# Five edits around one pass of a linear-attention and ternary feed-forward kernel: wout through DRAM, residual on VectorE, other slots for quantising, sums from a diagonal, two rows' exps together

## The chip, the cores and the metric

The kernel runs on the 8 NeuronCores of one Trainium2 chip, in two dies of four cores (0 to 3, 4 to 7). Every core does the whole computation for its own batch element and they do not exchange data. The metric is the device time in microseconds of the slowest core.

## The reference

The input x is 8 x 4096 x 1024 in float32; each core has one 4096 x 1024 block. Cut to what matters:

```python
n = layernorm(x)                       # first layer norm
a = layernorm(n) * ln_g + ln_b
h = silu(a @ W_hidden + b_hidden); v, gate = h[:, :2048], h[:, 2048:]
qk = silu(a @ W_qk + b_qk)
q, k = qk * gamma0 + beta0, qk * gamma1 + beta1
sim = einsum('id,iD->dD', q, k) / 4096          # 2048 x 2048
s = sum(softmax(sim, axis=-1), axis=-1)         # one number per row
x = x + ((v * s * gate) @ W_out + b_out + n)
y = layernorm(x)
x = x + gelu(y @ ternary(W1).T + b1) @ ternary(W2).T + b2
# ternary(w) = clip(round(w / mean(|w|)), -1, 1)
```

## The kernel before

Each of the five engines has its own program, written out by hand in order, and all waits are semaphores. SyncE (SP) issues nearly all DMAs in program order, so a wait in SP's program holds everything behind it; GpSimd (POOL) issues the DMAs that cast float32 to bf16. The stages are these.

1. Normalising and the qk product (to about 256 us). qk for all 4096 rows stays in SBUF as bf16. POOL adds up the column sums of qk over tiles into ssum, 128 partitions x 2048 (L454), while TensorE (PE) multiplies.
2. The Gram matrix qk^T qk in 16 rows of 128 (L624). Row r uses PSUM banks 0 to 3 for even r and 4 to 7 for odd r. ScalarE (ACT) copies the part right of the diagonal out (raw, L798), VectorE (DVE) evicts the whole row with a factor (evict_row, L940), and the parts left of the diagonal are transposed from the copies (mirror, L629). With the offsets beta, sim also needs the column sums S of qk in two forms: along the free axis on all partitions (ones^T ssum, L663, read by DVE into gsb, L932), and one value per partition and block (ssum^T ones, 16 matmuls of one column, L645, read into gam, L972). L663 stands behind row 0, in banks 4 to 7, L645 within row 1 in bank 4. Each row then goes through post (L945, L950, and the maximum L955) on DVE, exp (L803) on ACT with its sum, recip on DVE, rowsum (L808) on ACT. Rows are kept in three slots (simrow), the last in a fourth. The absolute values of W1 and W2 for the ternary scale are summed on ACT in between (wabs, L816).
3. Attention products, eight groups g of 512 tokens. A group has 32 hidden tiles u (L679, 8 matmuls each, five PSUM banks in turn); ACT takes v and gate with silu (L835), two tiles for one jj = u // 2, DVE makes A[jj] = v * s * gate (make_A, L1005). Then come eight blocks of the output product (L697), 16 matmuls each, in three banks; its first block reads A[0] to A[15] in order and waits for each. DVE adds the product to the residual (add_residual, L1041), takes the statistics (L1021, L1024), and norms into ybf (L1033); POOL raises to the power (power3) and adds fb2 (add_fb2, L523). POOL makes the residual from x: x * a1 + c1 (L511), then + b_out (L514), into one of six buffers xr. In groups 1 to 7, DVE also quantises ten of the 64 weight chunks for a group at jj from QFIRST on (quantize, L1013 and L1016), from two buffers qin; SP stores each chunk and loads the one after next. In group 0 the rows 13 to 15 of sim still go through post, exp, recip and rowsum between the tiles; make_A(0, jj) waits for the sum of row jj.
4. The feed-forward products (L712, L728) with the ternary weights, again in eight groups.

wout (16 tiles) is loaded from float32 by POOL with a cast, behind the 32 loads of whid, of which a load from the ninth on waits for the one eight before (L503). SP's order around this is: g1b, b1b, nTr(0); wabs; then, after row 15 of the Gram matrix, boutb, x 4 and 5, two qin; after post of row 15, x 0 to 3 and fb2b; then group by group. At the start of group g it loads the next nTr, stores the last y and x1 of the group before, loads four x, and then handles the chunks. In group 7 it loads the first feed-forward weights (w1s) when all A and all residuals are done (L373 to L377).

## Time and profile before

| | |
|---|---|
| median of 3 runs | 2086.91 us (2085.35 to 2087.02) |
| profiled execution, time of the slowest core | 2082.39 us |
| its span, first to last instruction | 2080.6 us (core 6); fastest core 2069.4 us |
| busy on core 6: PE, DVE, ACT, POOL | 98%, 35%, 33%, 21% of the span |
| mean granted TensorE clock | 0.996 to 0.999 of full speed |

A timeline row gives the start in us, the duration, the engine, the line of the kernel and the operation, output and inputs by the program's names, and how often it occurs; in brackets stands the idle time of the engine ahead of it and what ended that. Merged rows of matmuls can lack some of them in their count. The granted clock of 1.00 is 2.4 GHz and 0.50 is 1.2 GHz.

### The profile page before, as it was taken

Reading aid. Unit: us, or ns where it says so; the run is one execution under the profiler, and the core shown is the slowest. Engines: PE = TensorE matmul, PEld = TensorE weight load, DVE = VectorE, ACT = ScalarE, POOL = GpSimd, SP = SyncE. Lnnn points to the kernel's source line nnn. Section 1 sums busy time; section 2 is a strip of 40 time slices with the busy share of each in tenths; the row PEclk is TensorE's granted clock in tenths of the full one; section 3 lists DMA queues with packets and bytes.
Section 4 is the critical chain, followed back from the end, with each engine's and each line's share of the span. In section 5 each row is a group of like instructions: output and inputs, shape, how many; then the busy total and the mean of one; then the engine's idle time right before and its main releaser. Section 6 shows DMA issues by size and latency. Waiting matters only on the chain.

```text
span 2080.6 us, 26284 instructions; the slowest of 8 cores (2069.4 to 2080.6 us)
## 1 busy us (share of the span) xinstructions
PE 2035.7 (98%) x9545; PEld 947.5 (46%) x9710; DVE 723.1 (35%) x885; ACT 678.1 (33%) x1021; POOL 440.6 (21%) x347
## 2 busy tenths in 40 slices
PE   5999999999999999999999999999999999999999
PEld 2444445556444444444444444444444444444444
DVE  5664223468656666566666400000000000000001
ACT  5766506774712213123132140303121221213030
POOL 1878800002351523514325110000000000000000
PEclk9999999999999999999999999999999999999999
DMA  9665125896945455445454591111120202020101
GB/s 302 188 206 168 48 84 168 222 247 91 209 146 162 154 175 187 152 157 185 166 190 118 191 298 62 41 51 51 41 61 32 71 21 81 13 89 1 61 1 41
DMA packets 141725, 256.66 MB, mean 123 GB/s; under 512 B 70048, under 2 KB 70176, under 8 KB 139424
## 3 DMA queue, kind: packets, MB, share of 16 engines
q1 hardware_dynamic: 134656, 242.39, 36.4%
q0 software_dynamic: 6944, 12.59, 4.1%
q8 instruction: 80, 1.31, 0.3%
q14 instruction: 45, 0.37, 0.1%
HBM read 179.44 MB, written 73.40 MB: 122 GB/s over the span
## 4 chain that ended last, share of the span: by engine, by line
PE 88%; DMA 6%; DVE 3%; issue 2%; POOL 0%; SPq 0%; ACT 0%; DVEq 0%; POOLq 0%; ACTq 0%
PE psum L728 21%; PE psum L712 21%; PE psum L679 13%; PE psum L624 11%; PE psum L576 10%; PE psum L697 10%; DMA qin<-w 3%; DMA wout<-wout 2%; DVE qout L1016 1%; DVE qout L1013 1%; PE psum L629 1%; DMA whid<-whid 1%; POOL wout L507 0%; DVE bst L869 0%; SPq L367 0%
## 5 line engine op out<-in xcount | busy, mean ns | idle before, releaser
L679 PE MATMUL psum<-nTr,whid 128*128 128x512 bf16 x2007 | 441.5, 379 | 4.2 <-ACT v L835 1.9
L728 PE MATMUL psum<-w2s,h 128*128 128x512 bf16 x2008 | 441.2, 379 | 2.1
L712 PE MATMUL psum<-yTr,w1s 128*128 128x512 bf16 x2006 | 441.1, 379 | 2.2
L854 ACT ACTIVATE h<-psum,pp_sb 128x512 bf16<-128x512 f32 x256 | 175.8, 687 | 650.6 <-PE psum L712 650.6
L1090 DVE TENSOR_TENSOR xr<-psum,xr 128x512 f32<-128x512 f32 x64 | 44.2, 691 | 833.4 <-PE psum L728 833.4
L679 PEld LDWEIGHTS psum<-nTr,whid 128*128 128x128 bf16 x2048 | 200.1, 98 | 243.7 <-issue 2.8
L728 PEld LDWEIGHTS psum<-w2s,h 128*128 128x128 bf16 x2048 | 200.4, 98 | 241.6
L712 PEld LDWEIGHTS psum<-yTr,w1s 128*128 128x128 bf16 x2048 | 200.4, 98 | 241.6
L624 PE MATMUL psum<-qk 128*128 128x512 bf16 (+3 forms) x1280 | 239.9, 349 | 0.9 <-DVE gsb L932 0.9
L697 PE MATMUL psum<-wout,A 128*128 128x512 bf16 x1003 | 225.1, 383 | 9.6 <-DVE A L1005 5.1
L576 PE MATMUL psum<-wqk_sb,nTw 128*128 128x512 bf16 x878 | 197.5, 384 | 2.9 <-DVE nTw L893 1.6
L835 ACT ACTIVATE v<-psum,pp_sb 128x512 bf16<-128x512 f32 x128 | 87.9, 686 | 332.3 <-PE psum L679 322.4
L1005 DVE SCALAR_TENSOR_TENSOR A<-v,s_sb,gate 128x512 bf16<-128x512 bf16 x128 | 146.4, 1145 | 111.9 <-ACT gate L835 111.5
L624 PEld LDWEIGHTS psum<-qk 128*128 128x128 bf16 x1280 | 120.4, 98 | 115.4 <-issue 3.9
L697 PEld LDWEIGHTS psum<-wout,A 128*128 128x128 bf16 x1024 | 100.9, 99 | 132.5 <-issue 14.7
L454 POOL TENSOR_TENSOR ssum<-qk,ssum 128x512 f32<-128x512 bf16 x120 | 142.1, 1211 | 8.3 <-ACT qk L756 4.9
L576 PEld LDWEIGHTS psum<-wqk_sb,nTw 128*128 128x128 bf16 x896 | 87.9, 99 | 108.8 <-issue 6.7
L835 ACT ACTIVATE gate<-psum,pp_sb 128x512 bf16<-128x512 f32 x128 | 87.9, 687 | 113.2 <-PE psum L679 113.1
L518 POOL TENSOR_TENSOR pw<-pw,nhalf 128x1 f32<-128x1 f32 x32 | 30.6, 956 | 389.7 <-DVE pw L1026 389.7
L756 ACT ACTIVATE qk<-psum 128x512 bf16<-128x512 f32 x128 | 76.0, 594 | 57.2 <-PE psum L576 55.7
L1016 DVE SCALAR_TENSOR_TENSOR qout<-qin,thr,qout 128x1024 bf16<-128x1024 f32 x64 | 82.2, 1285 | 7.0 <-DVE qout L1013 0.5
L514 POOL TENSOR_TENSOR xr<-xr,boutb 128x1024 f32<-128x1024 f32 x32 | 78.6, 2455 | 4.7
(83 smaller groups left out, 1027.7 us busy)
## 6 DMA issues: line engine op xcount, KB each, us to landing
wabs<-w SPq DMA_DIRECT2D x64, 512.0 KB, 6.0
qin<-w SPq DMA_DIRECT2D x64, 512.0 KB, 3.9
xr<-x SPq DMA_DIRECT2D x32, 512.0 KB, 6.4
x_h<-xr SPq DMA_DIRECT2D x32, 512.0 KB, 3.2
xr<-x_h SPq DMA_DIRECT2D x32, 512.0 KB, 3.3
out<-xr SPq DMA_DIRECT2D x31, 512.0 KB, 2.6
xin<-x SPq DMA_DIRECT2D x26, 512.0 KB, 4.9
wstage<-wqk SPq DMA_DIRECT2D x16, 512.0 KB, 19.3
```

What stands on the lines that cost most here:

```text
L454: e.tensor_tensor(out=part, in0=qk[:, 4 * n:4 * n + 4, t, :], in1=part, op=ALU.add).then_inc(g_S, 1)
L514: e.tensor_tensor(out=xr[T % 6], in0=xr[T % 6], in1=boutb, op=ALU.add).then_inc(g_r1, 1)
L576: mm = e.matmul(bank(b), nTc(t // 4, c)[:, i * 128:(i + 1) * 128], wqk[:, n * 4096 + c * 512:n * 4096 + (c + 1) * 512], start=False, stop= ...
L624: mm = e.matmul(bank(4 * (r % 2) + b, lo * 128, 512 - lo * 128), qk[:, r, t, :], qk[:, 4 * b + lo:4 * b + 4, t, :], start=(t == 0), stop=( ...
L679: mm = e.matmul(bank(HBANK[ug % 5]), whid[u][:, c * 128:(c + 1) * 128], nTr[g % 2][:, c * 512:(c + 1) * 512], start=(c == 0), stop=(c == 7))
L697: mm = e.matmul(bank(4 + uo % 3), A[j][:, rows(i)], wout[j][:, n * 512:(n + 1) * 512], start=(j == 0), stop=(j == 15))
L712: mm = e.matmul(bank(uf % 4), w1s[j][:, c * 128:(c + 1) * 128], yTr[g % 2][:, c * 512:(c + 1) * 512], start=(c == 0), stop=(c == 7))
L728: mm = e.matmul(bank(4 + uo % 3), h1[j][:, rows(i)], w2s[j][:, n * 512:(n + 1) * 512], start=(j == 0), stop=(j == 31))
L835: e.activation(out=vgt[(ug // 2) % 2][hv], in_=bank(HBANK[ug % 5]), func=AF.Silu, bias=bhid[:, 16 * hv + jj:16 * hv + jj + 1]).then_inc(a_ ...
L854: e.activation(out=h1[j], in_=bank(uf % 4), func=AF.Gelu, bias=fb1[:, j:j + 1]).then_inc(a_g, 1)
L1005: e.scalar_tensor_tensor(out=A[jj], in0=vgt[i % 2][0], scalar=s_sb[:, jj:jj + 1], in1=vgt[i % 2][1], op0=ALU.mult, op1=ALU.mult).then_inc( ...
L1016: e.scalar_tensor_tensor(out=qout[k % 2], in0=qin[k % 2], scalar=hi, in1=qout[k % 2], op0=ALU.is_gt, op1=ALU.subtract).then_inc(v_q, 1)
```

## The change

Five edits, made together:

- *Output weight.* POOL casts wout from DRAM to a bf16 scratch in DRAM (woutb_h), ahead of the whid loads; SP loads it from there once row 15 of the Gram matrix is done.
- *Residual.* DVE makes x * a1 + b_out in one operation, at jj 12 to 15 of each group; c1 comes in as the scalar of the operation that adds the product. POOL's two operations go.
- *Quantising* starts at jj 2 of a group, not 6.
- *Sums by partition.* L645 goes. ACT copies S from PSUM into simrow[2]; DVE makes gsb from that in one operation, multiplies S by the identity in each block of 128 and sums each block, which gives gam.
- *exp.* In group 0, exp 13 and 14 stand together at jj 6, exp 15 at 9; rowsum 12 at jj 2, 13 and 14 at 8, 15 at 11.

```diff
...
 NABS = {1: 9, 2: 9, 3: 9, 4: 8, 5: 8, 6: 7, 7: 6, 8: 5, 9: 3}
-QFIRST = 6
+QFIRST = 2
 HBANK = [0, 1, 2, 3, 7]
...
     x1_h = scratch("x1_h", [NTOK, D], F32)
+    woutb_h = scratch("woutb_h", [16, 128, 1024], BF16)
     w1q_h = scratch("w1q_h", [32, 128, 1024], BF16)
...
             if k == 0:
-                e.wait_ge(p_Spp, 1)
+                e.wait_ge(p_S, 4)
             elif k >= 4:
...
         e.wait_ge(p_row, 16)
+        e.wait_ge(st_wo, 256)
+        for k in range(16):
+            e.dma_start(out=wout[k], in_=woutb_h[k]).then_inc(ld_wout[k // 4], 16)
         e.dma_start(out=boutb, in_=bout_d).then_inc(ld_bout, 16)
...
                 e.wait_ge(v_A, 128)
-                e.wait_ge(g_r1, 64)
+                e.wait_ge(v_r1, 32)
                 for j in range(32):
...
+        for k in range(16):
+            e.dma_start(out=woutb_h[k], in_=wout_d[k]).then_inc(st_wo, 16)
         for u in range(32):
...
-        for k in range(16):
-            e.dma_start(out=wout[k], in_=wout_d[k]).then_inc(ld_wout[k // 4], 16)
-        def residual(T):
-            e.wait_ge(ld_xr[T % 6], 16 * (T // 6 + 1))
-            e.tensor_scalar(out=xr[T % 6], in0=xr[T % 6], scalar1=a1[:, T:T + 1], scalar2=c1[:, T:T + 1],
-                            op0=ALU.mult, op1=ALU.add).then_inc(g_r1, 1)
-            e.wait_ge(g_r1, 2 * T + 1)
-            e.tensor_tensor(out=xr[T % 6], in0=xr[T % 6], in1=boutb, op=ALU.add).then_inc(g_r1, 1)
         def power3(T):
...
-        e.wait_ge(ld_bout, 16)
-        e.wait_ge(v_p2, 5)
         for g in range(NG):
...
                 add_fb2(4 * g - 1)
-            for T in range(4 * g, 4 * g + 4):
-                residual(T)
             if g == 0:
...
             elif r == 1:
-                e.wait_ge(v_S, 4)
+                e.wait_ge(a_S, 4)
             else:
...
                 mm = gram(r, b, 0)
-                if r == 1 and b == 3:
-                    for c in range(16):
-                        pm = e.matmul(bank(4, c, 1), ssum[:, rows(c)], onesf[:, 0:1], start=True, stop=True)
-                    pm.then_inc(p_Spp, 1)
             if r > 0:
...
                 e.wait_ge(a_raw, r)
-                if r == 1:
-                    e.wait_ge(v_p2, 6)
                 for c in range(4 * lowest, r):
...
             raw(r)
+            if r == 0:
+                e.wait_ge(st_nT[0], 64)
+                e.wait_ge(st_nT[1], 48)
+                for i, b in enumerate((1, 2, 3, 0)):
+                    e.wait_ge(p_S, i + 1)
+                    e.activation(out=simrow[2][:, b * 512:(b + 1) * 512], in_=bank(4 + b), func=AF.Copy).then_inc(a_S, 1)
             for k in range(done, done + NABS.get(r, 0)):
...
                 if g == 0 and hv == 1:
-                    if jj in (3, 6, 9):
-                        exp(12 + jj // 3)
-                    if jj in (2, 5, 8, 11):
-                        rowsum(12 + (jj - 2) // 3)
+                    if jj == 6:
+                        exp(13)
+                        exp(14)
+                    if jj == 9:
+                        exp(15)
+                    for r in {2: (12,), 8: (13, 14), 11: (15,)}.get(jj, ()):
+                        rowsum(r)
...
         e.wait_ge(ld_g1, 16)
-        for i, b in enumerate((1, 2, 3, 0)):
-            e.wait_ge(p_S, i + 1)
-            e.tensor_tensor(out=gsb[:, b * 512:(b + 1) * 512], in0=bank(4 + b),
-                            in1=g1b[:, b * 512:(b + 1) * 512], op=ALU.mult).then_inc(v_S, 1)
...
         evict_row(0)
-        e.wait_ge(p_Spp, 1)
-        e.tensor_tensor(out=gam, in0=bank(4, 0, 16), in1=g0n, op=ALU.mult).then_inc(v_p2, 1)
+        e.wait_ge(a_S, 4)
+        e.tensor_tensor(out=gsb, in0=simrow[2], in1=g1b, op=ALU.mult).then_inc(v_S, 1)
+        diag = simrow[2].rearrange("p (b j) -> p b j", j=128)
+        e.wait_ge(v_S, 1)
+        e.tensor_tensor(out=diag, in0=diag, in1=identf.unsqueeze(1).to_broadcast([128, 16, 128]),
+                        op=ALU.mult).then_inc(v_S, 1)
+        e.wait_ge(v_S, 2)
+        e.reduce_sum(gam, diag, axis=AX).then_inc(v_S, 1)
+        e.wait_ge(v_S, 3)
+        e.tensor_tensor(out=gam, in0=gam, in1=g0n, op=ALU.mult).then_inc(v_p2, 1)
         e.wait_ge(v_p2, 6)
...
         e.wait_ge(v_p2, 7)
-        e.wait_ge(v_S, 4)
         e.wait_ge(ld_b1, 16)
...
+        def residual(T):
+            e.wait_ge(ld_xr[T % 6], 16 * (T // 6 + 1))
+            e.scalar_tensor_tensor(out=xr[T % 6], in0=xr[T % 6], scalar=a1[:, T:T + 1], in1=boutb,
+                                   op0=ALU.mult, op1=ALU.add).then_inc(v_r1, 1)
         def add_residual(T):
-            e.wait_ge(g_r1, 2 * T + 2)
+            e.wait_ge(v_r1, T + 1)
             for n in range(2):
...
                 half = xr[T % 6][:, n * 512:(n + 1) * 512]
-                e.tensor_tensor(out=half, in0=bank(4 + (2 * T + n) % 3), in1=half,
-                                op=ALU.add).then_inc(v_x1, 1)
+                e.scalar_tensor_tensor(out=half, in0=bank(4 + (2 * T + n) % 3), scalar=c1[:, T:T + 1], in1=half,
+                                       op0=ALU.add, op1=ALU.add).then_inc(v_x1, 1)
             e.wait_ge(v_x1, 2 * T + 2)
...
                 if g == 0:
-                    if jj in (4, 7, 10):
-                        recip(13 + (jj - 4) // 3)
+                    if jj == 7:
+                        recip(13)
+                        recip(14)
+                    if jj == 10:
+                        recip(15)
                     if jj < 9:
...
                         quantize(chunks[jj - QFIRST])
+                if jj >= 12:
+                    if g == 0 and jj == 12:
+                        e.wait_ge(ld_bout, 16)
+                        e.wait_ge(v_p2, 5)
+                    residual(4 * g + jj - 12)
             T = 4 * g
...
             stats3(T)
```

## Rows read from the trace of the kernel before

**Rows 1.** The page, part 1: busy us of each engine
```profile
PE 2035.7 (98%) x9545; PEld 947.5 (46%) x9710; DVE 723.1 (35%) x885; ACT 678.1 (33%) x1021; POOL 440.6 (21%) x347
```

**Rows 2.** Cores: span and mean granted clock
```profile
core 4: 2075.3 us, clock 0.998
...
core 6: 2080.6 us, clock 0.996
```

**Rows 3.** Core 6, timeline of PE, 284 to 1260 us
```profile
295.21 3.63 PE L645 MATMUL psum<-onesf,ssum 128*128 128x1 f32 x32
298.70 15.66 PE L624 MATMUL psum<-qk 128*128 128x512 bf16 x64
...
548.78 10.52 PE L679 MATMUL psum<-nTr,whid 128*128 128x512 bf16 x47 [0.25 <-ACT v L835]
560.93 12.25 PE L679 MATMUL psum<-nTr,whid 128*128 128x512 bf16 x55 [1.63 <-ACT v L835]
...
579.18 26.59 PE L697 MATMUL psum<-wout,A 128*128 128x512 bf16 x114 [3.42 <-DMA wout<-wout]
605.62 55.42 PE L679 MATMUL psum<-nTr,whid 128*128 128x512 bf16 x251
...
665.77 24.55 PE L697 MATMUL psum<-wout,A 128*128 128x512 bf16 x111 [1.50 <-DVE A L1005]
...
834.54 26.23 PE L697 MATMUL psum<-wout,A 128*128 128x512 bf16 x111 [2.35 <-DVE A L1005]
...
1193.18 55.42 PE L712 MATMUL psum<-yTr,w1s 128*128 128x512 bf16 x251
```

**Rows 4.** Core 4, timeline of PE, 284 to 1200 us
```profile
303.14 13.97 PE L624 MATMUL psum<-qk 128*128 128x512 bf16 x64
...
581.11 26.81 PE L697 MATMUL psum<-wout,A 128*128 128x512 bf16 x116 [2.58 <-DMA wout<-wout]
607.75 55.42 PE L679 MATMUL psum<-nTr,whid 128*128 128x512 bf16 x256
...
1187.91 12.46 PE L712 MATMUL psum<-yTr,w1s 128*128 128x512 bf16 x57
```

**Rows 5.** Core 6, windows: length, busy by engine, clock, DMA share, GB/s
```profile
298.70:302.10 3.40, 3.40 (x11) 1.21 (x11) 2.70 (x3) 0.00 (x0) 0.00 (x0) 0.51 0.64 199
...
579.10:582.00 2.90, 2.82 (x7) 1.12 (x8) 0.69 (x1) 0.00 (x0) 1.39 (x1) 0.50 0.01 3
```

**Rows 6.** Core 6, timeline of ACT
```profile
284.08 1.77 ACT L798 ACTIVATE graw<-psum 128x1920 f32<-128x1920 f32 x1 [27.08 <-PE psum L624]
...
550.20 2.00 ACT L808 ACTIVATE simrow<-simrow,rz 128x2048 f32<-128x2048 f32 x1
...
555.29 1.28 ACT L803 ACT_TABLE_LOAD   x1 [1.85 <-DVE nmax L955]
...
559.99 0.69 ACT L835 ACTIVATE v<-psum,pp_sb 128x512 bf16<-128x512 f32 x1
```

**Rows 7.** Core 6, timeline of DVE
```profile
287.47 0.69 DVE L932 TENSOR_TENSOR gsb<-psum,g1b 128x512 f32<-128x512 f32 x1 [0.17 <-PE psum L663]
...
321.53 2.35 DVE L940 SCALAR_TENSOR_TENSOR simrow<-psum,g0n,g1b 128x2048 f32<-128x2048 f32 x1 [14.63 <-ACT graw L798]
...
831.59 0.75 DVE L1013 TENSOR_SCALAR qout<-qin,thr 128x1024 bf16<-128x1024 f32 x1 [3.24 <-DMA qin<-w]
```

**Rows 8.** Core 6, the chain that ended last, in order of time: start, duration
```profile
533.39 45.66 DMA wout<-wout
```

**Rows 9.** Core 6, timeline of SP's DMA issues
```profile
1167.49 19.00 SPq L377 DMA_DIRECT2D w1s<-w1q_h  x32
```

**Rows 10.** The page, part 6: KB each, median us to landing
```profile
xr<-x SPq DMA_DIRECT2D x32, 512.0 KB, 6.4
```

**Rows 11.** Core 6, groups of DVE instructions: busy, mean ns, idle time before
```profile
L1016 DVE SCALAR_TENSOR_TENSOR qout<-qin,thr,qout 128x1024 bf16<-128x1024 f32 x64 | 82.2, 1285 | 7.0 <-DVE qout L1013 0.5
```

**Rows 12.** Core 6, line 1005 from 600 to 690 us: duration ns min/median/max
```profile
L1005 DVE SCALAR_TENSOR_TENSOR A<-v,s_sb,gate x16: 743/750/2768, 610.2 to 664.9; 128x512 bf16<-128x512 bf16 x16
```

7 lines of the change are left out of this document (4 added, 3 removed).

## Prediction, made before the changed kernel was run

> **What bounds the kernel now.** I read the page first, then the cores, then TensorE's timeline on two cores, then what stands around each gap of it. The page's first row is the reason for that order: TensorE (PE) is busy 98% of the span, VectorE (DVE) 35%, ScalarE (ACT) 33%, GpSimd (POOL) 21% [rows 1]. Work moved between DVE, ACT and POOL is worth something only where PE has a gap, and PE's gaps are few enough to list. The cores are not alike: core 6 is the slowest with 2080.6 us, core 4 has 2075.3 [rows 2]. The metric is the slowest core, so the sum has to be made for several cores. The second feed-forward part takes the same on all of them: from its first matmul to the end it is 2080.6 - 1193.18 = 887.4 us on core 6 and 2075.3 - 1187.91 = 887.4 us on core 4 [rows 2, 3, 4]. All that differs, and all that the change touches, lies before it.
>
> On core 6 the timeline of PE between 284 and 1193 us shows these losses [rows 3]:
> - The 32 matmuls of L645 (the per-partition sums) start at 295.21 and the next product at 298.70: 3.5 us on PE's path. After them the granted clock is 0.51, the 1.2 GHz level, until 302.1 [rows 5]: 3.4 us at half speed, 1.7 us lost. On core 4 the same place shows no such drop (64 matmuls in 13.97 us against 15.66) [rows 3, 4].
> - In group 0 of the attention products, PE waits 0.25 us at 548.78 and 1.63 us at 560.93 for ACT's silu, and 3.42 us at 579.18 for the load of wout; the clock stands at 0.50 until 582, 2.9 us, 1.45 us lost [rows 3, 5].
> - In later groups PE starts the output product and then waits for the last A tile: 1.50 us at 665.77, 2.35 us at 834.54, and two smaller ones. The 111 matmuls behind the first take 24.55 us, those behind the second 26.23: the wait of 2.35 us dropped the clock too and cost 4.0 us, the one of 1.50 did not [rows 3]. Groups 1 to 7 last 1193.18 - 605.62 = 587.56 us.
> Core 4 does groups 1 to 7 without a wait in 1187.91 - 607.75 = 580.16 us, 82.88 each, so core 6 loses 7.4 us to late A tiles. Core 4 has the wout wait of 2.58 us, and its 116 matmuls behind it take 26.81 where 114 take 26.59 on core 6: the clock dropped there too, for about 1.5 us [rows 3, 4].
>
> **The change, part by part.** The sum is made against the profiled execution: span 2080.6, its time 2082.39. The median of the runs, 2086.91, lies 4.5 us above that; I carry the difference over unchanged.
>
> *Sums from the diagonal.* L645 goes: minus 3.5 us on every core, and minus 1.7 us where the clock fell behind it. In its place ACT copies four banks out of PSUM, right behind raw(0), which ends at 284.08 + 1.77 = 285.85. A copy of 128x512 is between ACT's 0.69 for a silu of that shape and 1.77 x 512 / 1920 = 0.47; I take 0.6. The first three banks are ready by then, the fourth at about 287.4 (DVE started on it at 287.47), so ACT ends at about 288.1, as DVE did at 288.16 [rows 6, 7]: PE restarts where it does now. Bounds: 0.1 earlier, or 0.7 later if one copy more queues up. DVE gets one 2048-wide multiplication by g1b, one by the identity and one reduction: at most 2.35 us each, as evict_row with its three inputs of that width [rows 7]. Evict_row(0) starts behind raw(0) and ends at 288.2; then 7.0 us, and some 0.6 of small operations, so post(0), another 7 us, ends near 303. Row 1 is due 5 us before today's 321.5, at 316, and DVE waits for it, as today it waits 14.6 us [rows 7]: that is the cover; if it were gone, 7 us. The wait of the mirrors for gam (v_p2) goes at no cost either way. SP may load wabs earlier by what PE's block took; ACT doesn't use the first before row 1's copy, so nothing.
>
> *wout by way of DRAM.* POOL issues 16 casting DMAs behind its column sums, which are waited for before the S matmuls, so before 284; the first whid issue behind them waits for row 3 in any case. The transfers: 16 into SBUF are in the chain from 533.39 for 45.7 us, shared with other loads [rows 8]. DRAM to DRAM has no row; I bound it by half of that, 23 us, and, doubled for the written bytes, 91 us; all is before SP asks for them at 515, and up to 230 us would be. SP then issues 16 loads of 256 KB from the bf16 scratch. The nearest row is w1s from its bf16 scratch: 32 issued in 19.0 us [rows 9], so 16 take SP 9.5 us, till 525. At today's rate of 45.7 us they would land at 570; half the bytes are read, so 23 us and 548; needed is wout 0 when the output product starts, near 573, and wout 12 (where PE waits now, after 12 matmuls) 2.7 us later. Queued behind them on SP: boutb, x 4 and 5, qin 0 and 1, none needed before jj 12 of the group. The last whid loads share the bandwidth: whid 31 is needed 8 matmuls before 573, and would have to be 23 us late at the worst; POOL issued wout behind it, and the first wout landed by the chain before 579, so it has come by about 535 now and by 558 then. So the 3.42 us and the 1.45 us go on core 6 (2.58 and 1.5 on core 4). If the cover failed, the same wait would stay.
>
> *exp 13 and 14 together.* One pair of table loads goes. An exp with its two loads took 559.99 - 555.29 = 4.7 us; an exp more in the same pair adds 2.0 (rowsum, a pass of the same width, likewise) [rows 6]. PE needs 1.73 us for a hidden tile (55.4 / 32) [rows 3]; tile 19 was free to start at 548.53 (548.78 less its wait), so tile 13 ends five tiles and the short threshold product earlier, at 539.8, and ACT is done with its gate at 540.5. post_max(14) is done by 540.4 on DVE: gate 5 ends at 537.1, then A 0.75 and the reduction 2.3. ACT: 540.5 + 6.7 = 547.2, silu 14 at 547.9, before 548.5: the wait of 0.25 us goes. Then gate 7, A(7) at 548.6, both reciprocals at 549.5, two rowsums to 553.5, gate 9 to 554.8. exp(15) waits for post_max(15); DVE does that behind post_b1(15) and A(8), 549.6 + 2.35 + 0.75 + 2.3 = 555.0, and ACT's table load, today at 555.29 for the same release [rows 6], comes at 555.15. PE's wait that ends at 560.93 then ends at 560.8; as PE has come without the 0.25 us, it grows from 1.63 to 1.75. The sum moves by 0.1 us; I take nothing. Bounds: 0.3 us gained, or 2.2 lost, if the wait grows by 0.6 and drops the clock (about 1.6) as that of 2.35 us did.
>
> *Residual on DVE.* POOL's two operations for each T go. DVE gets 32 SCALAR_TENSOR_TENSOR 128x1024: 1.28 us each, the row of L1016 [rows 11]. The operation that adds the product from PSUM gets a scalar more; bounds are 0 and, by L940 from PSUM (2.35 for 2048 columns, 0.59 for 512, and a fixed part), 0.1 us; it is not on PE's path, which has three banks there. The residuals lie at jj 12 to 15, where DVE has 3.46 us for each jj and an A of 0.75. Gain on the other side: A takes 0.75 us as a rule, but up to 2.77 in group 1, in the stretch where POOL adds [rows 12]. The Trainium skill (SBUF — State Buffer, Who interferes with whom) says that a VectorE instruction with two SBUF inputs waits for a whole GpSimd instruction that reads SBUF. The A row agrees in size; by that rule four residuals per group would be held some 2 us each if POOL added beside them, 8 us.
>
> POOL's only addition left in these groups, fb2, lies in the first two jj, so the sum has no such term.
>
> *Quantising from jj 2.* What makes A(15) late is seen on core 6 at 831.59: DVE has sat 3.24 us for a qin load, quantises, 2.1 us, and only then makes A(15), for which PE waits until 834.54 [rows 3, 7]. With chunks at jj 6 to 15, the quantising of jj 14 may end at most about 2.2 us late before PE is held (on time it ends 0.3 us after the hidden product, A(15) 0.85 later, and PE reaches tile 15 at +3.4). With chunks at jj 2 to 11, the last one on time ends 10 us before the end of the hidden product; then come four A and three residuals, 4 x 0.85 + 3 x 1.35 = 7.45 us, and 13.4 us to do them in: 5.95 us of lateness are allowed. The largest seen is 2.35 + 2.25 = 4.6 us. Against it: the four loads of x that SP issues at the start of a group, 6.4 us to landing [rows 10], now have the load of the group's third chunk right behind them, not 14 us later. I take 2 us more for it, a third of such a landing, and at most the whole. 4.6 + 2 = 6.6: at worst 0.6 us in a group. I take 0, and keep 0 to 3.6 us for the six groups. What waits behind a late DVE in mid-group is ACT's v two tiles on and PE five banks on, some 9 us; so PE isn't reached there. At the end, w1's loads now wait for the last residual, 1.3 us after A(15); they start 26 us ahead of need (1167.5 against 1193.2) [rows 3, 9], so nothing.
>
> **Sum.** Core 6: 5.2 + 4.9 + 7.4 = 17.5, span 2063.1. Core 4: 3.5 + 2.6 + 1.5 = 7.6, span 2067.7. Core 4 becomes the slowest, because it was 4.4 us behind at this place (303.14 against 298.70) for reasons that lie before the change. The span falls by 12.9 us, the profiled time to 2069.5, and the median to 2086.9 - 12.9 = 2074.0.
>
> **Rivals.**
> - *DVE becomes late in every group (slower).* Place: A(15) of groups 1 to 6. For: DVE waits for qin already [rows 7], the x loads are now ahead, and four residuals come at the end. Against: it needs more than 5.95 us of lateness. From there each of six groups pays what the wait at 834.54 cost, 4.0 us: 24 us in place of core 6's 7.4, against the 10.1 it keeps: 2080.6 - 10.1 - 7.4 + 24 = 2087.1 of span, 2093.4 by the median.
> - *The late A stay as they are.* Chunk loads are as slow as before and the x loads eat the added allowance: core 6 keeps losing 7.4 us, span 2070.5, time 2076.8.
> - *The paired exps drop the clock in group 0.* 2.2 us on each core, up to 3: 2076. For: only 0.12 us more is computed, but 2.35 us dropped it and 1.63 did not. The Trainium skill (TensorE: Matmul & The Clock Gate, Part 1) says that the gate's timing runs free of the kernel, so that the same gap can meet it differently; L645, with a drop on core 6 and none on core 4, agrees.
> - *Only the fixed part counts.* If in the timed runs the slowest core is one whose start was late and which had no wout wait, only the 3.5 us of L645 are left: 2083.4, no change by this measure.
> - *More comes back.* If the 4.5 us by which the runs exceed the profile are late A and clock, they go too: 2069.
>
> **How the numbers follow.** Forecast 0.60, with its own range 2070 to 2079; late A stay 0.10; clock of the pair 0.09; more comes back 0.08; fixed part only 0.06; DVE late 0.07. A measurement of this kernel can tell about 0.2%, 4.2 us, from no change. Faster 0.87, within 0.06, slower 0.07. The range is from 2067 (the case with more, and 2 us of noise) to 2080 (late A, and 3 us of bounds); it leaves out 0.13 and a little of the edges.
>
> **What would show it.** No matmul between the row 1 blocks, and 0.99 clock at once; no wait for wout and no drop near 575; the output products of groups 1 to 7 in one piece on core 6; A at 0.75 us in jj 2 to 7; qin waits at jj 4, not 14; one wait of 1.75 us left in group 0. It is wrong if DVE waits for qin over 6 us in total in a group, or if whid's last loads come behind wout's.

## The result, and the profile of the changed kernel

The changed kernel takes 2072.18 us (median of 4 runs, 2069.32 to 2077.54) where the kernel before takes 2086.97 (4 runs, 2085.35 to 2087.45): a ratio of 0.9935 with a 95% interval of 0.9921 to 0.9949, 14.8 us by the medians. The forecast was 2074.0 with a range of 2067 to 2080. The profiled execution took 2073.31 us. In some executions two or more cores show a granted clock of 0.985 or less and take 1 to 20% longer, whatever the kernel: the means of cores below leave these out, while the ratios leave out only the longer ones of them, which widens some intervals.

The cores, span and mean granted clock, to be held against [rows 2]:

```profile
core 0: 2071.7 us, clock 0.998
...
core 4: 2064.5 us, clock 0.999
...
core 6: 2063.6 us, clock 1.000
```

Core 6 came out at 2063.6, forecast 2063.1. The slowest core is 0, not 4.

Part 1 of the page (core 0), beside [rows 1], and from its part 6 the loads of x and of the weights to be quantised (KB each, median us to landing), beside [rows 10]:

```profile
PE 2038.1 (98%) x9678; PEld 943.2 (46%) x9678; DVE 739.4 (36%) x916; ACT 673.5 (33%) x1023; POOL 313.2 (15%) x283
```

```profile
qin<-w SPq DMA_DIRECT2D x64, 512.0 KB, 4.3
xr<-x SPq DMA_DIRECT2D x32, 512.0 KB, 8.6
```

GpSimd is 127 us less busy and VectorE only 16 us more, and neither number says by itself what the time does. TensorE's own timeline does. Core 0 (start, duration, operation, count, idle time ahead), beside [rows 3, 4]:

```profile
289.68 3.60 PE L652 MATMUL psum<-ssum,onesf 128*128 128x512 f32 x8
294.12 20.88 PE L619 MATMUL psum<-qk 128*128 128x512 bf16 x96 [0.84 <-ACT simrow L809]
...
561.09 12.25 PE L668 MATMUL psum<-nTr,whid 128*128 128x512 bf16 x56 [1.60 <-ACT v L831]
573.17 27.79 PE L686 MATMUL psum<-wout,A 128*128 128x512 bf16 x128
...
992.28 0.38 PE L686 MATMUL psum<-wout,A 128*128 128x512 bf16 x1 [1.23 <-DVE A L1008]
994.13 24.55 PE L686 MATMUL psum<-wout,A 128*128 128x512 bf16 x113 [1.48 <-DVE A L1008]
...
1184.28 55.42 PE L701 MATMUL psum<-yTr,w1s 128*128 128x512 bf16 x256
```

These seven lines are the whole story of the core. The one-column matmuls are gone, and row 1 of the Gram matrix is one run of 96 matmuls. The output product of group 0 is one run of 128, no longer stopped by wout. One wait of 1.60 us is left ahead of it. In the group that starts near 930 us two late A tiles cost 1.23 and 1.48 us, and the 113 matmuls behind them run at full speed (24.55 us, as behind the wait of 1.50 in [rows 3]).

The clock in the two places where [rows 5] show 0.51 and 0.50, on core 0 (length, busy by engine, granted clock, DMA share, GB/s):

```profile
294.20:297.60 3.40, 3.40 (x17) 1.51 (x17) 3.30 (x3) 0.00 (x0) 0.00 (x0) 1.00 0.85 92
573.00:576.00 3.00, 3.00 (x16) 1.35 (x15) 1.71 (x2) 0.69 (x1) 0.00 (x0) 1.00 0.00 0
```

**Where the time went.** A core's span before and after can be put together from five terms of TensorE's timeline: the start of the column sums S; the rows, from there to the first hidden product of group 0; eight groups of 82.88 us (663.04); what group 0, and what groups 1 to 7, take beyond that; and 887.4 us of the second part, the same in every kernel here.

| us | S starts | rows | group 0 extra | groups 1-7 extra | span |
|---|---|---|---|---|---|
| before, core 6 | 283.8 | 231.9 | 7.1 | 7.4 | 2080.6 |
| after, core 0 | 289.7 | 226.3 | 1.9 | 3.3 | 2071.7 |
| before, mean of 8 | 285.4 | 231.3 | 4.8 | 1.3 | 2073.2 |
| after, mean of 8 | 287.3 | 226.4 | 1.8 | 0.8 | 2066.8 |

By the means the change gives back 4.9 us in the rows, 3.0 in group 0 and 0.5 in the later groups, 8.4 in all; in this profile 2.0 of it was eaten by a later start of S. S follows row 0, which on core 0 begins at 262.06, before the first thing that the change adds (POOL's first cast, at 264.21). In the slowest core the same terms give 14.9 less 5.9.

**The sums from the diagonal.** ACT's four copies, and DVE's three passes, both on core 0 (beside [rows 6, 7]):

```profile
291.67 2.31 ACT L809 ACTIVATE simrow<-psum 128x512 f32<-128x512 f32 x4
```

```profile
294.15 2.28 DVE L967 TENSOR_TENSOR gsb<-simrow,g1b 128x2048 f32<-128x2048 f32 x1
296.53 2.29 DVE L971 TENSOR_TENSOR simrow<-simrow,identf 128x2048 f32<-128x2048 f32 x1
298.93 2.29 DVE L974 TENSOR_REDUCE gam<-simrow 128x16 f32<-128x2048 f32 x1
```

The copies end at 293.98 and TensorE goes on at 294.12, 0.84 us after the sums; before, it waited 0.94 there for DVE.

**wout.** SP's issues of the loads, and POOL's of the casts, on core 0 (the first beside [rows 9]):

```profile
516.23 20.32 SPq L342 DMA_DIRECT2D wout<-woutb_h  x16
```

```profile
264.21 7.85 POOL L506 DMA_DIRECT2D woutb_h<-wout  x16
```

The casts from DRAM to DRAM landed after 29.1 us by the median and 45.4 at the longest, long before 515. The loads landed 16.7 us after their issue by the median and 22.1 at the most; the last was issued at 534.3, so all had landed by 556.4.

**The exps.** ACT on core 0 in group 0, beside [rows 6]:

```profile
541.16 1.28 ACT L792 ACT_TABLE_LOAD   x1
542.46 2.00 ACT L792 ACTIVATE simrow<-simrow,nmax 128x2048 f32<-128x2048 f32 x1
544.46 1.99 ACT L792 ACTIVATE simrow<-simrow,nmax 128x2048 f32<-128x2048 f32 x1
...
547.85 0.69 ACT L831 ACTIVATE v<-psum,pp_sb 128x512 bf16<-128x512 f32 x1
...
555.45 1.28 ACT L792 ACT_TABLE_LOAD   x1
...
560.15 0.69 ACT L831 ACTIVATE v<-psum,pp_sb 128x512 bf16<-128x512 f32 x1
```

The silu behind the pair starts at 547.85, soon enough: no wait near 549. The one behind exp(15) starts at 560.15, and TensorE goes on at 561.09 after its 1.60 us. Two things hold exp(15) to 555.45 here, and they end within 0.2 us of each other: the maximum of row 15 on DVE, at 555.28, and on ACT itself the rowsums of rows 13 and 14 with the silus behind them, which keep it busy from 550.21 to 555.43. Before, ACT had time left and waited 1.85 us for the maximum [rows 6].

```profile
553.00 2.28 DVE L950 TENSOR_REDUCE nmax<-simrow 128x1 f32<-128x2048 f32 x1
```

**Quantising and the residual.** The groups of DVE on core 0 (busy, mean ns, idle time before), the second beside [rows 11]:

```profile
L1008 DVE SCALAR_TENSOR_TENSOR A<-v,s_sb,gate 128x512 bf16<-128x512 bf16 x128 | 120.9, 945 | 56.4 <-ACT gate L831 55.7
...
L1041 DVE SCALAR_TENSOR_TENSOR xr<-xr,a,boutb 128x1024 f32<-128x1024 f32 x32 | 40.9, 1278 | 0.0
```

Core 0 in the group that starts near 930 us, first SP's issues, then DVE:

```profile
943.40 3.88 SPq L318 DMA_DIRECT2D xr<-x  x4
...
948.10 0.64 SPq L322 DMA_DIRECT2D qin<-w  x1
```

```profile
958.87 0.75 DVE L1016 TENSOR_SCALAR qout<-qin,thr 128x1024 bf16<-128x1024 f32 x1 [7.19 <-DMA qin<-w]
...
967.16 0.75 DVE L1016 TENSOR_SCALAR qout<-qin,thr 128x1024 bf16<-128x1024 f32 x1 [2.76 <-DMA qin<-w]
...
991.39 0.74 DVE L1008 SCALAR_TENSOR_TENSOR A<-v,s_sb,gate 128x512 bf16<-128x512 bf16 x1
992.05 1.28 DVE L1041 SCALAR_TENSOR_TENSOR xr<-xr,a,boutb 128x1024 f32<-128x1024 f32 x1
993.25 0.74 DVE L1008 SCALAR_TENSOR_TENSOR A<-v,s_sb,gate 128x512 bf16<-128x512 bf16 x1
```

SP issues four loads of x in 3.88 us, and the load of the group's third chunk right behind them. It comes at 958.87, 10.8 us after its issue, and DVE has sat 7.19 us for it; waits of 2.76, 2.69, 0.79 and 1.12 us follow, as each next load goes out only when a buffer is free. DVE never gets back on time: between the last four A it makes a residual each, and A(14) ends at 992.13, A(15) at 993.99; TensorE stood ready for them. The last chunk is done at 987.75, where, by the prediction's reckoning, 10 us before the end of the hidden product (987.87) would be on time: 9.9 us late. What then follows takes 6.2 us, so 7.2 of the lateness are absorbed (its 13.4 less 6.2), and the other 2.7 are TensorE's two waits (1.23 + 1.48).

Two rows of the waits of core 0 (total, times, longest, in us) before:

```profile
ACT v L835 <- DVE A L1005: 14.3, 13, 1.2
...
DVE qout L1013 <- DMA qin<-w: 25.1, 30, 3.2
```

and after:

```profile
ACT v L831 <- DVE A L1008: 109.5, 52, 4.3
...
DVE qout L1016 <- DMA qin<-w: 74.5, 36, 7.5
```

Waits of DVE for its loads have tripled, and those of ACT for DVE are 7.7 times what they were, in a kernel that is faster. They lie in mid-group, where TensorE has other tiles ahead of it. In this profile only what is left of them at jj 14 and 15 counts.

### The profile page after: what moved, and what is told of

It is laid out like the page before. It is cut to its first block, busy times and chain, and to the rows that moved or that the text cites. A ratio compares the mean times of both kernels' runs of the same rounds, so it can differ in the third digit from the quotient of the medians.

```text
span 2071.7 us, 26342 instructions; the slowest of 8 cores (2063.0 to 2071.7 us)
## 1 busy us (share of the span) xinstructions
PE 2038.1 (98%) x9678; PEld 943.2 (46%) x9678; DVE 739.4 (36%) x916; ACT 673.5 (33%) x1023; POOL 313.2 (15%) x283
## 4 chain that ended last, share of the span: by engine, by line
PE 93%; DMA 3%; DVE 2%; issue 1%; SPq 1%; ACT 1%; POOL 0%; DVEq 0%; ACTq 0%; POOLq 0%
PE psum L717 21%; PE psum L701 21%; PE psum L668 19%; PE psum L619 11%; PE psum L686 11%; PE psum L571 8%; DMA qin<-w 1%; PE psum L624 1%; DMA xstage<-x 1%; SPq L264 0%; DVE bst L868 0%; DMA nTs<-xn_h 0%; ACT nTw L728 0%; DVE nTs L899 0%; DMA xin<-x 0%
## 5 line engine op out<-in xcount | busy, mean ns | idle before, releaser
L1008 DVE SCALAR_TENSOR_TENSOR A<-v,s_sb,gate 128x512 bf16<-128x512 bf16 x128 | 120.9, 945 | 56.4 <-ACT gate L831 55.7
L1019 DVE SCALAR_TENSOR_TENSOR qout<-qin,thr,qout 128x1024 bf16<-128x1024 f32 x64 | 82.2, 1285 | 7.0 <-DVE qout L1016 0.5
L935 DVE SCALAR_TENSOR_TENSOR simrow<-psum,g0n,g1b 128x2048 f32<-128x2048 f32 x16 | 37.6, 2349 | 127.8 <-ACT graw L787 127.5
```

Source lines behind the costliest of these rows:

```text
L1008: e.scalar_tensor_tensor(out=A[jj], in0=vgt[i % 2][0], scalar=s_sb[:, jj:jj + 1], in1=vgt[i % 2][1], op0=ALU.mult, op1=ALU.mult).then_inc( ...
L1019: e.scalar_tensor_tensor(out=qout[k % 2], in0=qin[k % 2], scalar=hi, in1=qout[k % 2], op0=ALU.is_gt, op1=ALU.subtract).then_inc(v_q, 1)
```

## Experiments

Two theories went into them. **A:** the time is the sum of TensorE's gaps and of the half-speed stretches behind them, part by part, as the prediction has it. **B:** the work taken from GpSimd is what pays: its additions of 2.35 us ran beside DVE's A tiles and held them up. All runs are in this table. "Mean core" is the mean of the eight spans over the timed runs of a kernel; the three blocks are three chips, each with its own runs of the kernel before. Group 0 extra and late A are read from the one profile of each kernel: what group 0, and what groups 1 to 7, take beyond 82.88 us each, the first as a range over the cores, the second as their mean. The changed kernel's two profiles have 0.8 and 0.3 of late A, so a difference of 0.5 there says nothing.

| kernel | ratio [95%] | mean core, us | group 0 extra | late A |
|---|---|---|---|---|
| before | | 2073.3 | 2.8 to 7.5 | 1.3 |
| a_diag: the diagonal alone | 0.9961 [0.9947, 0.9975] | 2067.3 | 2.4 to 5.2 | 1.0 |
| a_wout: wout alone | 0.9993 [0.9977, 1.0009] | 2071.7 | 2.2 to 2.7 | 1.2 |
| a_q2: quantising alone | 0.9994 [0.9953, 1.0035] | 2072.8 | 2.1 to 4.1 | 1.5 |
| a_res: residual alone | 1.0023 [0.9975, 1.0071] | 2074.0 | 2.1 to 8.4 | 3.3 |
| before | | 2073.2 | | |
| after_again: the changed kernel | 0.9935 [0.9903, 0.9967] | 2064.8 | 1.7 to 1.9 | 0.3 |
| u_exp: without the pair of exps | 0.9927 [0.9890, 0.9965] | 2064.7 | 2.1 to 2.4 | 0.8 |
| v_xlate: x loads later | 0.9912 [0.9873, 0.9950] | 2063.9 | 1.7 to 1.9 | 0.0 |
| v_exp: exps spread again | 0.9920 [0.9884, 0.9956] | 2062.6 | -0.1 to 0.1 | 0.5 |
| before | | 2078.0 | | |
| v_best: both | 0.9921 [0.9908, 0.9934] | 2064.0 | -0.1 to 0.1 | 0.5 |
| u_quant: quantising from jj 6 | 0.9943 [0.9929, 0.9957] | 2068.3 | 1.7 to 1.9 | 4.8 |
| u_res: residual on GpSimd | 0.9938 [0.9924, 0.9952] | 2066.9 | 1.7 to 2.9 | 0.7 |
| u_wout: wout as before | 0.9969 [0.9955, 0.9982] | 2071.0 | 7.0 to 10.5 | 0.4 |

The kernel before differs by 5 us in the mean core between chips (its group 0 extra and late A are those of the first profile), so a ratio is compared within a block first. The mean core is steadier than the time: in the kernel before, the slowest core stands 5.3 to 5.6 us above the mean on the three chips.

**One part alone.** a_diag is the kernel before with the sums from the diagonal:

```diff
-                if r == 1 and b == 3:
-                    for c in range(16):
-                        pm = e.matmul(bank(4, c, 1), ssum[:, rows(c)], onesf[:, 0:1], start=True, stop=True)
...
+                for i, b in enumerate((1, 2, 3, 0)):
+                    e.wait_ge(p_S, i + 1)
+                    e.activation(out=simrow[2][:, b * 512:(b + 1) * 512], in_=bank(4 + b), func=AF.Copy).then_inc(a_S, 1)
```

> The kernel before, with the sums from the diagonal alone. Theory A (the change is the sum of TensorE's gaps): the 3.5 us of the one-column matmuls go on every core, and 1.7 us more on the cores whose clock fell behind them, so 3.5 to 5.2 us faster; the wait before row 1 stays between 0.8 and 1.0 us; nothing moves in the groups. Rival B (the gain comes from VectorE being freed of GpSimd's additions): this part is worth its 3.5 us at most, and the clock drop stays, because the gap before row 1 causes it.

The ratio is 0.9961, and the mean core falls by 6.0 us, somewhat more than the 3.5 to 5.2 expected. Core 6's timeline of TensorE and the clock behind the sums:

```profile
289.72 20.88 PE L627 MATMUL psum<-qk 128*128 128x512 bf16 x96 [0.84 <-ACT simrow L817]
```

```profile
289.80:293.20 3.40, 3.40 (x17) 1.51 (x17) 3.30 (x3) 0.00 (x0) 0.00 (x0) 1.00 0.56 172
```

A gap of 0.84 us is still there and the clock stays at 1.00, on all eight cores; the rows take 226.3 to 226.6 us everywhere. So it was L645 and not the short gap that lowered the clock before. The other profiles bear this out: in all ten without L645 the rows take 226.3 to 226.6 us on all 80 cores, and in the four with it the clock fell on 20 of 32. In the kernel before, the rows took 230.0 us on three cores, 231.6 to 231.9 on four and 233.3 on core 5, which is 3.6, 5.3 and 6.9 us more than without L645: no time at half speed, some 3.4 us of it, or about twice as much (estimates from the loss, which is half of such a stretch). Core 5 of the kernel before shows the long one; the 0.64 is a mean of both levels, 1.2 GHz for about 2.5 of the 3.5 us and 2.4 GHz for the rest (windows as above):

```profile
297.60:301.00 3.40, 3.40 (x10) 1.19 (x11) 2.70 (x3) 0.00 (x0) 0.00 (x0) 0.50 0.59 212
301.00:304.50 3.50, 3.50 (x12) 1.38 (x11) 3.30 (x2) 0.00 (x0) 0.00 (x0) 0.64 0.95 371
```

a_wout is the kernel before with wout cast into the scratch and loaded by SP:

```diff
+        e.wait_ge(st_wo, 256)
...
+            e.dma_start(out=wout[k], in_=woutb_h[k]).then_inc(ld_wout[k // 4], 16)
...
+            e.dma_start(out=woutb_h[k], in_=wout_d[k]).then_inc(st_wo, 16)
```

> The kernel before, with the output weight cast from DRAM to DRAM alone. Theory A: the wait for wout (0.3 to 3.4 us by core) and the clock drop behind it (1.5 us on three cores) go, late A tiles stay: 2 to 5 us faster on the slowest core. Rival B: the same time as before within 2 us, since the late A tiles on the slowest core decide. Rival C: the 16 casting transfers in DRAM delay whid or wabs and give the gain back.

The wait for wout is gone on all cores and group 0 takes 2.2 to 2.7 us extra in place of 2.8 to 7.5. The mean core falls by 1.6 us; the ratio can't tell it from nothing. One core had 4.8 us of late A in its profile. The slowest of eight cores is another one as soon as one source of lateness goes.

a_q2 and a_res are the kernel before with one of the last two parts each:

```diff
-QFIRST = 6
+QFIRST = 2
```

> The kernel before, with quantising from jj 2 alone, the residual still on GpSimd. Theory A: the last chunk is done four tiles before the product, so the late A tiles of groups 1 to 7 go although VectorE waits more for qin (over 50 us in all instead of 38): 0 to 7 us faster by core. Rival B (GpSimd's additions are what makes A late): A tiles of up to 2.8 us now meet the quantising at jj 2 to 7, the late tiles stay or grow, no gain.

```diff
-            for T in range(4 * g, 4 * g + 4):
-                residual(T)
...
+                if jj >= 12:
...
+                    residual(4 * g + jj - 12)
```

> The kernel before, with the residual on VectorE alone, at jj 12 to 15, behind the quantising that stays at jj 6 to 15. Theory A: VectorE has 0.85 + 2.15 + 1.35 = 4.35 us to do for each tile of 3.46 us in the last four, so A(15) comes at least 3 us later in the six groups with ten chunks, each waits 1 to 5 us, some with a clock drop: 10 to 30 us slower. Rival B (relief from GpSimd's additions carries the change): faster or the same, as A falls from 1145 to about 800 ns on average.

Neither gains: 0.9994 and 1.0023. a_res takes GpSimd's additions away just as the whole change does, and theory B would have it faster; late A goes from 1.3 to 3.3 us, and there was some on every core. Here a relief could still hide behind a new delay, but u_res (below) has all the additions back on GpSimd and its ratio, 0.9938, is that of the whole change within its interval. So B falls. That the additions hold DVE up is true all the same, and a_q2 shows it: the quantising at jj 2 to 5 now stands beside them, on core 0 an A takes 1309 ns by the mean (1133 before) and the second operation of the quantising 1488 (1285), and ACT waits for A on each core 164 to 172 us in all and up to 6.7 us at a time, where before it was 8 to 15 us in all. TensorE has a wait of 0.19 us from it in mid-group on two cores, no more, and the mean core is 0.5 us shorter. What makes late A in a_res is seen on DVE of core 3, where the residuals stand beside the quantising:

```profile
658.91 0.75 DVE L997 SCALAR_TENSOR_TENSOR A<-v,s_sb,gate 128x512 bf16<-128x512 bf16 x1
659.57 0.75 DVE L1005 TENSOR_SCALAR qout<-qin,thr 128x1024 bf16<-128x1024 f32 x1
660.42 1.28 DVE L1008 SCALAR_TENSOR_TENSOR qout<-qin,thr,qout 128x1024 bf16<-128x1024 f32 x1
661.62 1.28 DVE L1030 SCALAR_TENSOR_TENSOR xr<-xr,a,boutb 128x1024 f32<-128x1024 f32 x1
662.82 0.75 DVE L997 SCALAR_TENSOR_TENSOR A<-v,s_sb,gate 128x512 bf16<-128x512 bf16 x1
```

From one A to the next it is 3.91 us, and a jj of TensorE lasts 3.46. Over the last tiles that adds up to some 1.5 us, 0.45 for each, not to the tens of microseconds that I had expected: only a few tiles with a residual stand ahead of A(15), and DVE's former waits for qin take up part of the rest (3 to 10 us are left of them in the profile, where before it was 20 to 38).

**The whole, with one part undone.** after_again is the changed kernel as it is, on another chip:

> The changed kernel once more, as the reference for the three beside it. 0.6 to 0.8% faster than before; the rows take 226.4 us on every core, one wait of 1.6 us in group 0, late A tiles on some cores, 0 to 3 us.

The ratio is 0.9935 again; its interval is wide, and by the medians of the runs that the mean core is taken from it is 2070.4 against 2079.5, 9.1 us. The mean core falls by 8.4 us, which is the sum of the terms in the first table. Core 4 has one late A (0.72 us) and core 7 two (0.95 and 0.41).

u_exp puts each exp back in its own pair of table loads:

```diff
-                    if jj == 6:
-                        exp(13)
-                        exp(14)
-                    if jj == 9:
-                        exp(15)
+                    if jj in (3, 6, 9):
+                        exp(12 + jj // 3)
```

> The changed kernel with the exps of rows 13, 14, 15 in their old places (jj 3, 6, 9) and the rowsums at 2, 5, 8, 11. Theory A (the pair is worth nothing, since the second wait only grows by what the first loses): group 0 has two waits, 0.25 to 0.30 and 1.63 us, and is at most 0.3 us longer. Rival: the pair took part in the gain, 2 us or more come back.

The wait of 0.25 to 0.31 us is back, the last wait is 1.62 to 1.64 in place of 1.60 to 1.63, group 0 is 0.5 us longer and the time the same (2064.7 and 2064.8 in the mean core).

u_wout has wout again where it was:

```diff
-            e.dma_start(out=wout[k], in_=woutb_h[k]).then_inc(ld_wout[k // 4], 16)
+            e.dma_start(out=wout[k], in_=wout_d[k]).then_inc(ld_wout[k // 4], 16)
```

> The changed kernel with wout cast into SBUF behind whid as before. Theory A: a wait of TensorE for wout of 0.3 to 4 us on most cores after twelve matmuls of the first output product, with a clock drop behind waits over 2 us: group 0 is 0.3 to 6 us longer; 1 to 4 us slower than the changed kernel on the slowest core. Rival: no wait, since the rows end 5 us earlier but POOL's loads follow the rows too.

All eight cores wait for wout, 3.26 to 5.58 us where 0.3 to 4 were expected, and group 0 takes 7.9 us extra by the mean of the cores where the changed kernel takes 1.8. The ratio is 0.9969, against 0.9935 of the changed kernel. The changed kernel itself was not run on this chip. In the same block u_wout lies 7.0 us above v_best in the mean core. Between 1.8 us (group 0 alone) and 3.1 (if the gains of v_xlate and v_exp add up) of that are v_best's two further edits (below), so wout is worth an estimated 3.9 to 5.2 us by the mean core and 6.0 by the profile, 0.2 to 0.3%. Core 3, TensorE's timeline and two windows behind the wait:

```profile
574.13 28.04 PE L683 MATMUL psum<-wout,A 128*128 128x512 bf16 x116 [5.58 <-DMA wout<-wout]
```

```profile
574.10:577.50 3.40, 3.37 (x9) 1.24 (x10) 0.75 (x1) 0.00 (x0) 0.00 (x0) 0.50 0.00 0
577.50:581.00 3.50, 3.50 (x12) 1.37 (x11) 0.00 (x0) 0.00 (x0) 0.00 (x0) 0.66 0.00 0
```

The transfer in the chain of this core took 48.78 us, where [rows 8] have 45.66. That TensorE reaches wout earlier doesn't explain it: in a_diag the rows are as short, and the waits are 0 to 2.93 us. POOL's issues of whid and wout follow the rows, so they move with them. What makes this transfer longer here, the chip (its kernel before is 4.8 us slower too than that of the second block) or another part of the change, is open, and so is whether a_wout's 1.6 us would be more on this chip.

u_quant and u_res undo the other two:

```diff
-QFIRST = 2
+QFIRST = 6
```

> The changed kernel with quantising back at jj 6 to 15, so that VectorE's residual stands behind it. Theory A (the two edits belong together): late A tiles in most groups, 2 to 8 us per core as in the run with the residual alone (mean 3.3), while VectorE waits less than 15 us for qin; 0.3 to 0.5% faster than before instead of 0.65%. Rival: no difference from the changed kernel, as the late tiles come and go with the loads' luck.

```diff
-                if jj >= 12:
...
-                    residual(4 * g + jj - 12)
...
+            for T in range(4 * g, 4 * g + 4):
+                residual(T)
```

> The changed kernel with the residual back on GpSimd, quantising from jj 2. Theory A: late A tiles of 1 to 2 us per core on average, as in the run with quantising from jj 2 alone, since A and GpSimd's additions hold each other up; qin waits under 40 us because VectorE comes later. 0.55 to 0.65% faster than before. Rival (the residual on VectorE is what brings qin waits of 60 us and the late tiles that are left): no late A, as fast as the run with late x loads.

With the residuals on DVE but the quantising late (u_quant), every core loses time to late A, 1.3 to 7.8 us; core 4 pays most (TensorE's timeline):

```profile
662.21 26.14 PE L686 MATMUL psum<-wout,A 128*128 128x512 bf16 x111 [2.48 <-DVE A L1008]
```

111 matmuls in 26.14 us, not 24.55: this wait of 2.48 us dropped the clock, as the one of 2.35 did in [rows 3]. A longer one need not, as core 6 of a_diag shows, where 114 matmuls take 25.20 us at a granted clock of 1.00 behind a wait of 2.93, against 26.59 behind the wait of 3.42 in [rows 3]:

```profile
574.93 25.20 PE L694 MATMUL psum<-wout,A 128*128 128x512 bf16 x114 [2.93 <-DMA wout<-wout]
```

With the residuals on GpSimd and the quantising early (u_res) late A is 0.7, and the ratio, 0.9938, is that of the changed kernel within its interval. The two edits belong together in one direction: early quantising is what makes room for the residual on DVE. Moving the residual there gains nothing that a run shows for certain. What u_res has and the changed kernel has not are waits of 0.2 to 0.8 us in group 0 on four cores and one group with 3.4 us on core 0, of which 1.77 is a wait of TensorE for ACT in mid-group: with A held up by GpSimd's additions, ACT waits for A up to 7.0 us there, and that can reach TensorE. Of the change's 8.4 us of the mean core the diagonal alone gives 6.0 and wout alone 1.6, on another chip; that leaves 0.8 for the other three edits together, no more than such means differ.

**Better versions.** v_xlate sends the four loads of x out one at a time, behind SP's steps for the group's fourth to seventh chunks (a step stores a chunk and loads the one after next):

```diff
                 for i, k in enumerate(quant_chunks(g)):
...
                         load_q(k + 2)
+                    if 3 <= i < 7:
+                        next_x(4 * g - 7 + i)
```

> The changed kernel, with SP's four loads of x in each group issued one by one behind chunks 3 to 6 instead of ahead of all chunks. Theory A (the waits for qin at jj 4 come from standing behind the x loads): the longest wait for qin falls from 5 to 7.5 us to under 4, the total of 54 to 75 us to under 45, no late A tile on any core, 0 to 3 us faster than the changed kernel. Rival (the waits are the two buffers' own round trip, loads of 4.3 us in median): the total stays over 50 us and late A tiles stay.

No core has a late A in any group. The two rows of waits on core 0:

```profile
ACT v L837 <- DVE A L1014: 16.5, 10, 3.0
...
DVE qout L1022 <- DMA qin<-w: 41.2, 31, 3.7
```

The longest wait for qin on any core falls from 7.5 us in the first profile of the changed kernel (6.8 in the second) to 4.4, where under 4 was expected. That the loads of x are behind core 0's late A is shown by the rows above for that group, and this removal agrees; it is one profile, and in v_best, with the same edit, a little late A is back. It is worth 0.9 us of the mean core; its median, 2067.8, lies 2.6 us under the changed kernel's on the same chip; the two intervals overlap.

v_exp has all three post operations of row 15 on DVE at jj 6, where they stood at jj 6, 7 and 8 (rows 13 and 14 stay), and moves the rowsums of rows 13, 14 and 15 from jj 8, 8 and 11 to 10, 11 and 13:

```diff
-                    for r in {2: (12,), 8: (13, 14), 11: (15,)}.get(jj, ()):
+                    for r in {2: (12,), 10: (13,), 11: (14,), 13: (15,)}.get(jj, ()):
...
-                    if jj < 9:
+                    if jj < 6:
                         (post_gs, post_b1, post_max)[jj % 3](13 + jj // 3)
+                    if jj == 6:
+                        post(15)
```

> The changed kernel, with the whole post of row 15 on VectorE at jj 6, before A(7), and ScalarE's rowsums of rows 13, 14, 15 at jj 10, 11, 13. By the theory that the last 1.6 us wait of group 0 comes from two rowsums right ahead of exp 15, ScalarE has caught up by jj 9 and the wait goes: group 0 is 1.6 us shorter on every core. Rival: the wait only moves to a later tile, as the same passes still stand between the tiles.

Group 0 then has no wait at all. TensorE on core 6:

```profile
541.85 27.79 PE L668 MATMUL psum<-nTr,whid 128*128 128x512 bf16 x125
569.47 27.79 PE L686 MATMUL psum<-wout,A 128*128 128x512 bf16 x126
```

The mean core falls by 2.2 us; group 0 says 1.8. Saving a table load had not touched this wait. In the changed kernel exp(15) was held by the maximum of its row and by the two rowsums ahead of it, to within 0.2 us of each other; v_exp moves both, and either alone should have left the wait by the rows above, but that was not tried.

v_best has both edits.

> The changed kernel with both orders mended: x loads behind chunks 3 to 6, and post of row 15 at jj 6 with the rowsums at jj 10, 11, 13. Theory A: no wait of TensorE over 0.2 us from group 0 to 7 on any core, every core takes 226.4 us for the rows, 663.2 us for the eight groups and 887.4 us for the rest; 1.6 us less than the run with late x loads, 0.9 to 1.1% faster than before. Rival: one of the two orders disturbs the other, and late A tiles of 1 us or more come back.

0.9921 [0.9908, 0.9934], 14.0 us of the mean core on a chip where the kernel before is 5 us slower. Group 0 has no wait. Cores 6 and 7 still have late A, 0.27 to 0.67 us each, with waits for qin of up to 4.1 us. So its time can't be told from those of v_xlate and v_exp, the expected 1.6 us below v_xlate is not shown, and I can't say that the two add up.

## Why the prediction was right, and where it missed

- **Sums from the diagonal: right.** 3.5 us, and 5.2 where the clock fell, were forecast; 3.6 and 5.3 came. Not foreseen: the stretch at half speed can be twice as long (6.9 us in all, core 5). The restart at ACT's pace was right (0.84 us against 0.94), and so was DVE's slack: gam is done at 301.77, row 0's post ends at 309.2, and DVE still waits 12.96 us for row 1. The Trainium skill (TensorE: Matmul & The Clock Gate, Part 1) has the gate's timing run free of the kernel, so that the same work meets it differently from run to run. Three outcomes at the same instructions, on 3, 4 and 1 cores of one execution, agree with it, and so does a wait of 2.08 us that dropped the clock beside one of 2.97 that did not.
- **wout: right in its result, mis-sized on the way.** SP's 16 issues took 20.32 us, not 9.5. The last load came by 556.4, not 548, and the need was 573: the cover stood, with 17 us left where I had counted 25. The casts in DRAM lay within the bounds (29 and 45 us; 23 and 91).
- **The exps: right.** The wait of 0.25 us went, the other is 1.60 (forecast 1.75), the clock didn't drop, and no gain can be seen in the time (u_exp).
- **Residual on DVE: right.** 1278 ns each (forecast 1.28), 749 against 691 ns for the addition with a scalar. A's mean fell from 1145 to 945 ns. GpSimd's remaining addition, fb2, still does what the others did: on core 0 13 A in the first two jj of groups 1 to 7 take 2.4 to 2.9 us, such as the one from 940.57 to 943.47 beside a POOL addition from 940.58 to 942.92, and the one from 937.19 to 939.71 beside an addition from 936.81 to 939.16; both end 0.55 us after the addition. The Trainium skill (SBUF — State Buffer, Who interferes with whom) says that a VectorE instruction with two SBUF inputs and a GpSimd one that reads SBUF exclude each other for the whole instruction. These two rows agree with it. The forecast gave the relief no price of its own, and that was right: no run shows one in the time.
- **Quantising from jj 2: the term that was mis-sized.** The step said that the x loads make the third chunk "2 us more" late, "a third of such a landing, and at most the whole" of 6.4 us, and "at worst 0.6 us in a group". Measured were a landing of 8.6 us, one of 10.8 for the load behind them, a wait of 7.19 us, and 3.0 us of TensorE's time in one group on core 0, 2.0 on core 6, 0.7 on core 7. The mechanism and the allowance of about 6 us were as said: five cores lost 0.2 us or less. In core 0's worst group the lateness was 9.9 us (4.6 + 2 forecast) and what the end of the group absorbed 7.2 (5.95 forecast). v_xlate, which changes only this, has no late A.
- **The sign of being wrong came, and was ill chosen.** The prediction calls itself wrong if DVE waits for qin over 6 us in total in a group. It waited 14.6 us in the group shown, and 54 to 75 us over the groups on every core. The time hardly moved, because most of these waits lie early in a group: what counts is how late the last chunk is, not the sum of the waits. Of the other signs, "the output products of groups 1 to 7 in one piece on core 6" did not come true either (2.0 us of late A in one group), and A was at 0.75 us from jj 2 on, as said.
- **The slowest core: wrong.** I took each core's start of S from the profile of before. It is not a property of the core: 288.2 on core 4 before, 285.9 after; 283.8 and 289.7 on core 0. It varies by 3 to 8 us between the cores of one profile, and what sets it was not tried. So core 6's 2063.6 against 2063.1 is in part luck: 2.0 us of late A were not forecast, and an earlier start of S (0.9) and 0.6 less in the rows and group 0 made up for most of them.
- **The offset of 4.5 us: wrong.** I carried over that the runs' median lay 4.5 us above the profiled execution. After, it lies 1.1 below. The span forecast was 4.0 us short (2067.7; 2071.7 came: 1.5 by a later start of S, 3.3 by late A, less 0.9 in the rows and group 0), the time of the profiled execution 3.8 (2069.5; 2073.31 came), and the offset 5.6 too much, so the median missed by only 1.8 us. The two errors cancelled: that the median came out so close is luck, and the sum was not that good.

Of the rivals, "DVE becomes late in every group" did not come about, though its first half did (waits for qin of over 6 us). "The late A stay as they are" was true in part, of core 0 (3.3 us, where core 6 had lost 7.4). "The paired exps drop the clock" and "only the fixed part counts" (2083.4) fell. "More comes back" was half true: the 4.5 us went, but the span came out 4.0 longer than forecast. What these 4.5 us were is not shown; each offset holds one profiled execution against a few others.

## What to carry to other kernels

When one engine is busy 98% of the time, list its gaps on several cores, price each with the half-speed stretch behind it, and judge an edit by the gap that it closes; the busy time that it takes from other engines says little, and waits between them may triple without harm, until one of them grows long enough to reach the bottleneck (1.77 us once, in u_res). A metric that is the slowest of eight cores hides a gain on single terms: compare the mean of the cores as well, and undo a part within the whole as well as doing it alone (wout: 0.07% by the slowest core alone, an estimated 0.2 to 0.3% within; early quantising: nothing alone, and the cover for the residual within). Before a load is moved ahead in time, look at what is issued just before it on its queue: a 512 KB load behind four others took 10.8 us, and with the four sent one by one no wait for such a load was over 4.4 us.

## What the runs showed of the chip that was not expected

- One-column float32 matmuls count as busy TensorE time (32 in 3.6 us), yet the clock fell to 0.50 behind or within them on five of eight cores; the wait of 0.84 us on its own dropped it on none.
- A disturbance can cost a longer time at half speed, 0.50 over 3.4 us and 0.64 to 0.66 over the next 3.5: behind L645 on core 5, and behind the wait of 5.58 us in u_wout.
- The length of a wait does not settle whether the clock falls. In the 14 profiles no wait of TensorE in the attention groups of up to 1.98 us dropped it, and all 11 of 3.26 us and more did. Between them it went either way: 2.08, 2.35, 2.48, 2.58 and 2.92 us dropped it, 2.19, 2.78, 2.93 and 2.97 did not.
- SP needed 20.32 us to issue 16 loads of 256 KB, 1.27 us each and up to 3.8 for one, in a stretch in which the DMA share stood at 0.96 to 1.08; it was 19.0 us for 32 of the same size [rows 9], 0.6 each.
- Sixteen casts from DRAM to DRAM, 256 KB written each, landed 29.1 us after their issue by the median and 45.4 at the longest.
